# Seven PSUM banks instead of three for the opening units of a cross-attention and expert kernel

## Chip, cores and metric

The kernel runs on one core of a Trainium2 chip. The metric is the device time of one execution in microseconds (us). In what follows PE is TensorE, DVE is VectorE, ACT is ScalarE, POOL is GpSimd, SP is SyncE, and SPq is its queue of DMA issues.

## What is computed

Eight batches of 256 rows attend, in 16 heads, to 1601 rows of a context each; then come a layer norm and a mixture of eight experts (two per row) beside a shared one.

```python
sup = jax.nn.relu(sup_feat @ W_fc.T + b_fc)           # the context's rows
ref = jax.nn.relu(ref_feat @ W_fc.T + b_fc)           # the layer norm of x
q = (ref @ W_q.T + b_q).reshape(bs, N1, G, DG)
k = (sup @ W_k.T + b_k).reshape(bs, -1, G, DG)
aff = jnp.einsum('bqhd,bkhd->bhqk', q, k) * (1.0 / np.sqrt(DG))
p = jax.nn.softmax(aff, axis=-1)
out_h = jnp.einsum('bhqk,bkf->bhqf', p, sup)
attn = jnp.einsum('bqhf,hjf->bqhj', out_h, Wv).reshape(bs, N1, FEAT) + b_v
...
x = x + _L0_xattn_ref(_layernorm(x, axis=-1), ctx_2048, ...)
x = x + _L0_ffn_ref(_layernorm(x, axis=-1), ...)
```

## The kernel before

**Phases.** The attention runs in 32 phases: 8 batches by 4 groups of four heads. In a phase, `pe_transposed_scores` (L520) makes 13 tiles of transposed scores in two large PSUM tiles, `st0` and `st1`, of two banks each; ACT takes their exponential into `prob`, and PE multiplies it with the values into the bank `acc`. Each column of the transposed scores has its maximum subtracted inside the product: row 96 of `qst` holds the negated maxima. So the scores of a phase are computed twice. First come 32 plain scores (`pe_score`, L499), which DVE reduces to maxima (`dve_score`, L776); PE transposes the maxima (`pe_turn_max`, "tm", L508), ACT negates them into `mrow` (L686), and SP sends them by a small DMA into row 96 of `qst` (`sp_max_row`, L994). The first transposed score of a phase waits for that DMA (`row_in`, L522).

**Units.** All other products on PE are *units*: the plain scores ("S"), the layer `fc` of a chunk of the context ("f"), its projections to keys ("p") and values ("v"), their likes for x ("xturn", "xfc", "xp", "xres") and others. The context comes in chunks of 384 or 450 rows, four to a batch, and each chunk has two units of each kind. A unit writes one of three side banks, which another engine then reads out: ACT for "f" (L649), "v" (L682) and the first part of "p" (L670), DVE for the second part of "p" (L772) and for "S" (L781). The units are numbered in the order in which they are issued; the unit n takes bank n % 3, and `bank_free` (L414) makes PE wait until the bank's last unit has been read out. With that count, kept per bank in `side_free`, other engines wait for a unit's evacuation as well (`unit_out`, L411).

**The opening.** Before the phases there is the list `PRE` (L199): 78 units, written out by hand, for five chunks, x of batch 0, the 32 scores of phase 0 and the first eight scores of phase 1. Every engine walks through that list in its order. In the opening the tiles `st0` and `st1` are empty but for 24 transposes of the identity at the start. The scores of phase 0 wait for `qst` (L1357) and, at scores 0, 8, 16 and 24, for the keys of the four chunks of batch 0 (`first_in`): SP copies these straight from `parts` to `kst`, by six DMAs a chunk (`sp_first_keys`, L934). The ends of the opening are: the transpose of the maxima, two "v" units around it, the eight scores of phase 1, and then the body's first transposed scores.

**SP's order in the opening.** For each chunk in turn: the six key DMAs (L940), the two stores of its key parts to HBM (L931), for batch 0 also loads of queries (L967), then the stores of its values (L952, L955). After the third and the fourth chunk come loads of the keys of phase 1 (L973) from HBM, behind a wait for the stores; after the fourth also the loads of the values (L991, L992) and a chunk of the context (L924). The row of maxima (L996) comes last, behind the stores of the fifth chunk.

Of the kernel before, what the change touches and what calls it, by code (L numbers as in the profile page):

```python
# [25 lines left out]
KT = -(-NK // P)  # L26
# [17 lines left out]
FIRST_RANGES = [(0, 384), (384, 384), (768, 384), (1151, 450)]  # L44
SCORES = len(RANGES) * GQ
BANKS = 3


def key_rows(kt):
    return min(P, NK - kt * P)  # L50
# [167 lines left out]
class Unit:  # L218

    def __init__(self, n, later=None):
        self.n, self.later, self.bank = n, later, n % BANKS

    def count(self, value, each):
        return value if self.later is None else value + each * self.later

    def full(self):
        return self.count(self.n + 1, UNITS)

    def out(self):
        return self.count(self.n // BANKS + 1, UNITS // BANKS)

    def free(self):
        return self.count(self.n // BANKS, UNITS // BANKS)


PRE_AT = {u: n for n, u in enumerate([u for u in PRE if u[0] not in NO_BANK])}
PRE_UNITS = len(PRE_AT)
BODY_AT, AT_END = {}, PRE_UNITS  # L240
for _b in range(B):
    for _g in range(GROUPS):
        for _s in range(KT):
            for _kind, _arg in items_of(_b, _g, _s):
                if _kind not in NO_BANK:
                    BODY_AT[_b, _g, _kind, _arg] = AT_END
                    AT_END += 1
UNITS = BODY_AT[2, 0, "p", 0] - BODY_AT[1, 0, "p", 0]
assert UNITS % BANKS == 0, UNITS
LOOP_TO = 6  # L250
assert all(BODY_AT[b, 0, "p", 0] == BODY_AT[1, 0, "p", 0] + UNITS * (b - 1) for b in range(2, LOOP_TO + 1))


def before_unit(u):
    return Unit(PRE_AT[u])


def body_unit(b, at, g, kind, arg):

    n = BODY_AT[at, g, kind, arg]  # L260
    return Unit(n) if isinstance(b, int) else Unit(n, b - at)

# [27 lines left out]
def attention(nc, t, k, x, ctx_t, x1, rows_at, gate_w, gate_up, down, w_at, slot_x, sums):  # L292
# [6 lines left out]
    with ExitStack() as ctx:  # L299
# [3 lines left out]
        def sem(name):  # L303
            return ctx.enter_context(nc.semaphore(name))
# [30 lines left out]
        st = [ctx.enter_context(nc.psum_tensor(f"st{i}", [P, 4 * NQ], F32)) for i in range(2)]  # L335
        acc = ctx.enter_context(nc.psum_tensor("acc", [P, 512], F32))
        side = [ctx.enter_context(nc.psum_tensor(f"side{i}", [P, 512], F32)) for i in range(BANKS)]

        side_full = sem("side_full")
        side_free = [sem(f"side_free{i}") for i in range(BANKS)]  # L340
        raw_in, xin_in = t.raw_in, t.xin_in
        hi_c = sem("hi_c")
        lo_c = sem("lo_c")
# [56 lines left out]
        def known(value):  # L400

            return not (isinstance(value, int) and value <= 0)

        def after(eng, s, value):
            if known(value):
                eng.wait_ge(s, value)
# [113 lines left out]
        def pe_transposed_scores(pe, p, g, s):  # L520
            if s == 0:
                pe.wait_ge(row_in, 16 * (p + 1))  # L522
            after(pe, exp_done, KT * p + s - 1)
            rows, into = key_rows(s), st[(KT * g + s) % 2]
            for i in range(GP):
                mm = pe.matmul(into[0:rows, i * 2 * NQ:(i + 1) * 2 * NQ],  # L526
                               t.kst[0:97, GP * g + i, s * P:s * P + rows],
                               t.qst[0:97, GP * g + i, :], start=True, stop=True)
            mm.then_inc(st_full, 1)
# [368 lines left out]
        def sp_lent_free(sp):  # L898

            b, g = divmod(LENT_FROM - 1, GROUPS)  # L900
            unit_full(sp, body_unit(b, b, g, "S1", SCORES - 1))
            sp.wait_ge(exp_done, KT * (LENT_FROM - 1) + 8)
            sp.wait_ge(mx_done, LENT_FROM + 1)
            parts_stored(sp, PHASES)
            values_stored(sp, PHASES)
            sp.wait_ge(q_out, 16 * B)
# [41 lines left out]
        def sp_store_values(sp, u_val, b, c):  # L948
            tiles, q = chunk_tiles(c), len(CHUNKS) * b + c
            vst, out = vst_of(q), v2_out if second(q) else v_out  # L950
            unit_out(sp, u_val[0])
            sp.dma_start(v_at[b][:, tiles[0][0]:tiles[0][0] + 2, :], vst[:, 0:2, :]).then_inc(out, 16)  # L952
            unit_out(sp, u_val[1])
            for i, (kt, _, rows) in enumerate(tiles[2:]):
                sp.dma_start(v_at[b][0:rows, kt, :], vst[0:rows, 2 + i, :]).then_inc(out, 16)  # L955
# [58 lines left out]
        def resid_unit(b, at):  # L1014

            if at == 0:
                return before_unit(("xres", 0, 0))
            return body_unit(b - 1, at - 1, 1, "xres", 0) if isinstance(b, int) else                 Unit(BODY_AT[1, 1, "xres", 0] - UNITS, b - 1)

        def last_scores(units):  # L1020

# [5 lines left out]
        def body_scores(b, at, g):  # L1027
            return last_scores([body_unit(b, at, g, "S1", n) for n in range(AHEAD, SCORES)])
# [10 lines left out]
        with nc.Block() as block:  # L1039
# [95 lines left out]
            def _(pool):  # L1135
# [22 lines left out]
                def body(b, at):  # L1158
                    for g in range(GROUPS):
# [6 lines left out]
                        if g == 1 and at > 0:  # L1166
                            pool_residual(pool, b, resid_unit(b, at))
# [10 lines left out]
                        if p == 0:  # L1178
                            pool_residual(pool, b, resid_unit(b, at))
# [149 lines left out]
            def _(pe):  # L1329
# [38 lines left out]
                def body(b, at):  # L1368
                    for g in range(GROUPS):
                        p = GROUPS * b + g  # L1370
                        for s in range(KT):
                            pe_transposed_scores(pe, p, g, s)
                            for kind, arg in items_of(at, g, s):
                                if kind == "V":
# [104 lines left out]


def ffn(nc, ident, both, x1, rows_at, w_at, slot_x, out):

    with ExitStack() as ctx:
# [149 lines left out]
        with nc.Block() as block:  # L1633
# [287 lines left out]
            def _(pe):  # L1921
# [92 lines left out]
                def up_half(n, w, dst, o, full, load):  # L2014
                    i, loaded = 0, None
                    for a, part in ((xgh, 0), (xgh, WE), (xgl, 0)):
                        for ck in range(KC):
                            mm = pe.matmul(dst[:, :], a[n % 2][:, ck, :],  # L2018
                                           wall[:, bass.ds(w * W2 + part + ck * 2 * I + o, I)],
                                           start=(i == 0), stop=(i == 3 * KC - 1))  # L2020
                            i += 1
                            if i == 3 and load is not None:
                                loaded = load(n + 1)
                    mm.then_inc(full, 1)
                    return loaded
# [55 lines left out]
def attend(nc, t, k, x, ctx_t, w_fc, b_fc, w_q, b_q, w_k, b_k, w_v, b_v, x1, rows_at, gate_w, gate_up, down, w_at,  # L2081
           slot_x, acc):
    with ExitStack() as ctx:
# [39 lines left out]
        t.xin_in = ctx.enter_context(nc.semaphore("xin_in"))  # L2123
        t.weights, t.w_q, t.b_v = [w_fc, w_k, w_v], w_q, b_v
        attention(nc, t, k, x, ctx_t, x1, rows_at, gate_w, gate_up, down, w_at, slot_x, acc)


# [90 lines left out]
```

## Time and profile before

| | us |
|---|---|
| median of three runs | 1262.87 |
| lowest and highest | 1259.87 and 1264.06 |
| span of the profiled execution, first to last instruction | 1261.2 |
| PE busy in it | 1210.1 |
| DVE busy | 800.7 |
| ACT busy | 689.0 |
| POOL busy | 361.0 |

The page gives the busy time of each engine, 40 slices of the span, the DMA queues, the chain that ended last and the costliest groups of instructions. For a change in the first 82 us its totals say only what the later time is bound by; the opening has to be read in the views by stretch, in the timelines, and in the waits. The profiled execution's own time is told only by its span.

### The profile page before, as it was taken

How to read it: one execution, taken by the hardware profiler on the slowest of the kernel's cores; microseconds unless marked ns; L12 is line 12 of the kernel's file. 1: busy time of each engine (PE TensorE's matmuls, PEld its weight loads, DVE VectorE, ACT ScalarE, POOL GpSimd, SP SyncE). 2: the span in 40 equal slices, each digit the busy share in tenths (PEclk: the TensorE clock that was granted, in tenths of full speed). 3: DMA queues.
4: the chain of work that ended last, by engine and by line, in shares of the span. 5: the costliest groups of instructions: out<-in, count | busy, mean ns of one | idle time of the engine just before them, and what ended most of it. 6: DMA issues, size and time to landing. Idle time of an engine off the chain costs nothing. (4 is left out here: it accounts for less than half of the span.)

```text
span 1261.2 us, 23345 instructions
## 1 busy us (share of the span) xinstructions
PE 1210.1 (96%) x8574; PEld 910.0 (72%) x8574; DVE 800.7 (63%) x1682; ACT 689.0 (55%) x954; POOL 361.0 (29%) x282
## 2 busy tenths in 40 slices
PE   7789999999999999999999999999999997999997
PEld 6667777777777777777777777766556885788885
DVE  4566676777777776767777676777855442444443
ACT  4446666666666666666666666656674222222221
POOL 2103233322332232323232233311202651233332
PEclk8999999999999999999999999999999998999999
DMA  5686566678768666677776666666344939733332
GB/s 146 198 229 182 171 184 172 187 208 217 211 200 236 200 191 205 193 209 217 204 220 188 195 185 172 173 187 154 87 132 174 361 129 352 217 55 51 56 53 37
DMA packets 162284, 224.94 MB, mean 178 GB/s; under 512 B 65583, under 2 KB 132023, under 8 KB 162174
## 3 DMA queue, kind: packets, MB, share of 16 engines
q1 hardware_dynamic: 147998, 191.12, 53.2%
q0 software_dynamic: 9216, 16.46, 6.1%
q10 hardware_dynamic: 4960, 15.86, 3.6%
q8 instruction: 72, 1.18, 0.4%
q14 instruction: 38, 0.31, 0.1%
HBM read 128.40 MB, written 93.58 MB: 176 GB/s over the span
## 5 line engine op out<-in xcount | busy, mean ns | idle before, releaser
L781 DVE TENSOR_REDUCE mx<-side 128x1 f32<-128x400 f32 (+2 forms) x1024 | 535.2, 569 | 145.6 <-PE side L505 133.9
L607 ACT ACTIVATE prob<-st 128x1024 f32<-128x1024 f32 (+1 forms) x416 | 412.9, 1022 | 180.2 <-PE st L526 178.4
L505 PE MATMUL side<-kst,qst 96*128 96x400 f32 (+2 forms) x1024 | 325.8, 377 | 4.0 <-DVE mx L781 2.6
L505 PEld LDWEIGHTS side<-kst,qst 96*128 96x128 f32 x1024 | 186.9, 188 | 114.0 <-issue 42.0
L526 PE MATMUL st<-qst,kst 97*128 97x512 f32 (+1 forms) x832 | 264.7, 400 | 1.1 <-ACT prob L607 0.4
L538 PE MATMUL acc<-prob,v 128*32 128x256 f32 (+1 forms) x3328 | 208.1, 383 | 0.0
L526 PEld LDWEIGHTS st<-qst,kst 97*128 97x128 f32 (+1 forms) x832 | 148.1, 186 | 10.4 <-ACT prob L607 2.3
L814 POOL TENSOR_TENSOR clo<-raw,chi 128x768 fp32r<-128x768 f32 (+1 forms) x32 | 60.8, 1902 | 319.5 <-ACT chi L643 319.5
L538 PEld LDWEIGHTS acc<-prob,v 128*32 128x32 f32 (+1 forms) x3328 | 94.2, 109 | 80.2 <-issue 23.6
L1715 POOL DMA_INDIRECT out<-yg,rows_of x39 | 60.8, 1558 | 163.3 <-DMA out<-yg,rows_of 104.3
L820 POOL TENSOR_TENSOR flo<-fc,fhi 128x768 fp32r<-128x768 f32 (+1 forms) x26 | 49.9, 1918 | 180.1 <-ACT fhi L659 180.1
L1905 ACT ACTIVATE sg<-pg 128x512 f32<-128x512 f32 x39 | 23.3, 598 | 116.4 <-PE pg L2018 106.6
L1826 DVE TENSOR_TENSOR hgl<-pu,hgh 128x512 fp32r<-128x512 f32 x39 | 27.0, 692 | 83.9 <-ACT hgh L1899 82.0
L772 DVE SCALAR_TENSOR_TENSOR parts<-side,bias,parts 128x384 fp32r<-128x384 f32 (+1 forms) x64 | 40.6, 635 | 51.6 <-ACT parts L670 51.6
L847 POOL TENSOR_TENSOR piece<-piece,piece_hi 128x1024 fp32r<-128x1024 f32 x27 | 64.2, 2377 | 2.2
L489 PE MATMUL side<-whi,fhi 128*128 128x256 f32 (+1 forms) x208 | 61.1, 294 | 3.7 <-DVE parts L772 2.1
L649 ACT ACTIVATE fc<-side,bias 128x384 f32<-128x384 f32 (+1 forms) x64 | 38.1, 595 | 48.0 <-PE side L468 41.8
L2018 PE MATMUL pu<-wall,xgs 128*128 x234 | 63.8, 408 | 0.0
L2018 PE MATMUL pg<-wall,xgs 128*128 x234 | 62.2, 400 | 1.1 <-DVE xgs L1804 1.0
L2033 PE MATMUL py<-wall,hgh 128*128 x312 | 51.8, 308 | 8.9 <-DVE hgl L1826 8.9
L489 PE MATMUL side<-wlo,fhi 128*128 128x256 f32 (+1 forms) x208 | 58.4, 281 | 0.0
L489 PE MATMUL side<-whi,flo 128*128 128x256 f32 (+1 forms) x208 | 58.4, 281 | 0.0
(197 smaller groups left out, 1687.5 us busy)
## 6 DMA issues: line engine op xcount, KB each, us to landing
kst<-parts_at SPq DMA_DIRECT2D x90, 400.2 KB, 5.8
parts_at<-parts SPq DMA_DIRECT2D x48, 384.0 KB, 6.6
wall<-w_at ACTq DMA_DIRECT2D x10, 1536.0 KB
w_at<-piece_hi SPq DMA_DIRECT2D x27, 512.0 KB, 6.7
w_at<-piece SPq DMA_DIRECT2D x27, 512.0 KB, 5.9
v<-v_at SPq DMA_DIRECT2D x32, 408.0 KB
raw<-ctx_t SPq DMA_DIRECT2D x24, 384.0 KB, 5.5
piece<-gate_up SPq DMA_DIRECT2D x18, 512.0 KB, 4.7
```

The lines of the kernel that those rows point to most:

```text
L489: mm = pe.matmul(side[u.bank][0:rows, j * D:(j + 1) * D], a[:, k, o:o + rows], wt[:, 2, k, :], start=(n == 0), stop=(n == 3 * KC - 1))
L505: pe.matmul(side[u.bank][:, 0:w], t.qst[0:96, pair, col * P:(col + 1) * P], t.kst[0:96, pair, o:o + w], start=True, stop=True).then_inc(si ...
L526: mm = pe.matmul(into[0:rows, i * 2 * NQ:(i + 1) * 2 * NQ], t.kst[0:97, GP * g + i, s * P:s * P + rows], t.qst[0:97, GP * g + i, :], start ...
L538: mm = pe.matmul(acc[32 * j:32 * j + 32, 0:NQ], t.v[0:rows, g, kt, VS * j:VS * j + 32], prob[0:rows, kt, j * NQ:(j + 1) * NQ], start=(kt = ...
L607: act.activation(prob[0:rows, s, :], st[(KT * g + s) % 2][0:rows, :], ACT.Exp, scale=float(DH) ** -0.5).then_inc(exp_done, 1)
L781: dve.tensor_reduce(mx[:, p % 2, hq, r:r + 1], side[u.bank][:, 0:ranges_of(p)[r][1]], AX.X, ALU.max)\
L814: pool.tensor_tensor(clo[:, :, 0:w], raw[:, :, 0:w], chi[:, :, 0:w].bitcast(F32), ALU.subtract)\
L820: pool.tensor_tensor(flo[:, :, 0:w], fc[:, :, 0:w], fhi[:, :, 0:w].bitcast(F32), ALU.subtract)\
L847: pool.tensor_tensor(piece[:, :].bitcast(F32R), piece[:, :], piece_hi[:, :].bitcast(F32), ALU.subtract)\
L1715: pool.indirect_dma_start(out=out, out_offset=bass.IndirectOffsetOnAxis(ap=rows_of[:, n:n + 1], axis=0), in_=yg[:, n % YG, :], in_offset=N ...
L2018: mm = pe.matmul(dst[:, :], a[n % 2][:, ck, :], wall[:, bass.ds(w * W2 + part + ck * 2 * I + o, I)], start=(i == 0), stop=(i == 3 * KC - 1))
L2033: mm = pe.matmul(py[1][:, 0:D], a[:, f, :], wall[:, bass.ds(w * W2 + part + WD + f * D, D)], start=(i == 0), stop=(i == 3 * FT - 1))
```

## The change

Units of the opening take one of seven banks in turn: the three side banks and the four banks of `st0` and `st1`, which are listed behind them in `side`. The turn is set so that the last three units of the opening fall on the side banks 0, 1 and 2, as they did; the four units ahead of them are the last users of the score banks. The units of the body keep three banks, and count on from the opening's uses of each. The first two transposed scores of phase 0 wait until all opening units in the two banks that they write have been read out. The part of `Unit` that counted for a loop is taken out; the program is written out in full in both versions, so this alters no instruction.

```diff
+SCORE_BANKS = 4
+ALL_BANKS = BANKS + SCORE_BANKS
...
-    def __init__(self, n, later=None):
-        self.n, self.later, self.bank = n, later, n % BANKS
...
+    def __init__(self, n):
+        self.n = n
+        if n < PRE_UNITS:
+            self.bank, self.used = opening_bank(n), len([i for i in range(n) if opening_bank(i) == opening_bank(n)])
+        else:
+            self.bank = (n - PRE_UNITS) % BANKS
+            self.used = opening_uses(self.bank) + (n - PRE_UNITS) // BANKS
 
     def full(self):
+        return self.n + 1
 
     def out(self):
+        return self.used + 1
 
     def free(self):
+        return self.used
+
+
+def opening_bank(n):
+
+    return (n - PRE_UNITS + BANKS) % ALL_BANKS
+
+
+def opening_uses(bank):
+
+    return len([n for n in range(PRE_UNITS) if opening_bank(n) == bank])
...
         side = [ctx.enter_context(nc.psum_tensor(f"side{i}", [P, 512], F32)) for i in range(BANKS)]
+        side += [st[i][:, j * 512:(j + 1) * 512] for i in range(2) for j in range(2)]
 
         side_full = sem("side_full")
-        side_free = [sem(f"side_free{i}") for i in range(BANKS)]
+        side_free = [sem(f"side_free{i}") for i in range(ALL_BANKS)]
...
             if s == 0:
                 pe.wait_ge(row_in, 16 * (p + 1))
             after(pe, exp_done, KT * p + s - 1)
+            if KT * p + s < 2:
+                for bank in (BANKS + 2 * s, BANKS + 2 * s + 1):
+                    pe.wait_ge(side_free[bank], opening_uses(bank))
             rows, into = key_rows(s), st[(KT * g + s) % 2]
```

## Rows read from the trace of the kernel before

**Rows 1.** The page: span, and busy time of each engine.

```profile
span 1261.2 us, 23345 instructions
PE 1210.1 (96%) x8574; PEld 910.0 (72%) x8574; DVE 800.7 (63%) x1682; ACT 689.0 (55%) x954; POOL 361.0 (29%) x282
```

**Rows 2.** By stretch: length, busy PE, PEld, DVE, ACT, POOL, PEclk, DMA share, GB/s.

```profile
38.70:82.00 43.30, 32.05 (x168) 25.44 (x169) 27.17 (x53) 13.68 (x24) 4.34 (x3) 1.00 0.73 211
100.00:1000.00 900.00, 890.60 (x6773) 640.29 (x6770) 640.85 (x1360) 577.13 (x747) 260.31 (x198) 1.00 0.68 194
```

**Rows 3.** PE's waits, 38.7 to 82 us: total, times, longest; the two largest.

```profile
PE side L468 <- DVE parts L772: 5.4, 5, 1.2
PE side L468 <- ACT fc L649: 1.2, 3, 0.5
```

**Rows 4.** PE by stretch: length, busy PE, PEclk, DMA share, GB/s.

```profile
38.78:57.95 19.17, 13.59 (x71) 1.00 0.63 199
57.95:66.96 9.01, 7.29 (x45) 1.00 0.80 238
66.96:76.84 9.88, 7.16 (x39) 1.00 0.95 237
76.84:81.97 5.13, 3.98 (x17) 1.00 0.54 153
```

**Rows 5.** PE's timeline: start, duration, instruction, idle time before and its releaser.

```profile
38.78 0.61 PE L505 MATMUL side<-kst,qst 96*128 96x384 f32 x2 [1.12 <-DMA qst<-q_at]
...
76.84 0.28 PE L511 MATMUL side<-ident,mxr 128*8 128x128 f32 x1
...
81.97 0.63 PE L526 MATMUL st<-qst,kst 97*128 97x512 f32 x2
```

**Rows 6.** SP's timeline: start and duration of DMA issues, count.

```profile
28.65 3.78 SPq L940 DMA_DIRECT2D kst<-parts  x6
...
57.41 3.84 SPq L940 DMA_DIRECT2D kst<-parts  x6
61.29 1.09 SPq L931 DMA_DIRECT2D parts_at<-parts  x2
...
65.72 0.79 SPq L955 DMA_DIRECT2D v_at<-vst  x2
66.63 1.26 SPq L973 DMA_DIRECT2D kst<-parts_at  x3
...
78.64 0.73 SPq L996 DMA_DIRECT2D qst<-mrow  x1
```

**Rows 7.** DMAs issued at 51.4, 60.5, 61.9, 78.3, 80.4: count, KB, us to landing.

```profile
kst<-parts SPq DMA_DIRECT2D x1, 48.0 KB, 3.0
...
kst<-parts SPq DMA_DIRECT2D x1, 56.1 KB, 2.2
...
parts_at<-parts SPq DMA_DIRECT2D x1, 449.0 KB, 3.6
...
v_at<-vst SPq DMA_DIRECT2D x1, 136.0 KB, 1.9
...
kst<-parts_at SPq DMA_DIRECT2D x1, 400.2 KB, 7.2
```

**Rows 8.** DMA by stretch: length, PEclk, DMA share (1 is all engines), GB/s.

```profile
65.50:66.50 1.00, 1.00 0.06 22
...
68.00:76.00 8.00, 1.00 1.08 275
...
78.50:80.00 1.50, 1.00 0.77 277
```

**Rows 9.** PE by stretch, columns of rows 4: the clock's two low spells.

```profile
14.20:21.10 6.90, 5.30 (x21) 0.51 0.22 66
82.50:85.90 3.40, 3.40 (x13) 0.50 1.02 214
```

**Rows 10.** The row of maxima on ACT, 70 to 140 us, by its line.

```profile
L689 ACT ACTIVATE mrow<-side x3: 248/266/267, 77.5 to 136.0; 8x128 fp32r<-8x128 f32 x3
```

More of the change, by code:

```diff
@@ L218 @@
 class Unit:
-    def __init__(self, n, later=None):
-        self.n, self.later, self.bank = n, later, n % BANKS
-    def count(self, value, each):
-        return value if self.later is None else value + each * self.later
+    def __init__(self, n):
[5 more added lines that the diff above has]
+            self.used = opening_uses(self.bank) + (n - PRE_UNITS) // BANKS
     def full(self):
-        return self.count(self.n + 1, UNITS)
+        return self.n + 1
     def out(self):
-        return self.count(self.n // BANKS + 1, UNITS // BANKS)
+        return self.used + 1
     def free(self):
-        return self.count(self.n // BANKS, UNITS // BANKS)
+        return self.used
[3 more added lines that the diff above has]
+    return len([n for n in range(PRE_UNITS) if opening_bank(n) == bank])
 PRE_AT = {u: n for n, u in enumerate([u for u in PRE if u[0] not in NO_BANK])}
@@ L247 @@
                     AT_END += 1
[L248 to L251, printed above, removed]
 def before_unit(u):
@@ L258, in body_unit @@
 def body_unit(b, at, g, kind, arg):
-    n = BODY_AT[at, g, kind, arg]
-    return Unit(n) if isinstance(b, int) else Unit(n, b - at)
+    return Unit(BODY_AT[at, g, kind, arg])
 def ranges_of(p):
@@ L1017, in resid_unit @@
                 return before_unit(("xres", 0, 0))
-            return body_unit(b - 1, at - 1, 1, "xres", 0) if isinstance(b, int) else                 Unit(BODY_AT[1, 1, "xres", 0] - UNITS, b - 1)
+            return body_unit(b - 1, at - 1, 1, "xres", 0)
         def last_scores(units):
```

## The prediction

> **What bounds the kernel now.** I read the page's totals first, then the busy time by stretch, then who ends TensorE's waits in the opening, then SyncE's queue and the DMA engines. TensorE (PE) is busy 96% of the span [rows 1], and 99% of the long middle: 890.6 of 900 us, at full clock [rows 2]. So whatever the opening gives up arrives undiminished at the end, as long as the middle stays as it is: every phase follows the one before it on PE. The opening is different. From 38.7 us, where the first score runs, to 82 us, where the first transposed score runs, PE is busy 32.05 of 43.30 us and VectorE (DVE) 27.17 [rows 2]. No engine is full there. The waits of PE name DVE and ScalarE (ACT): 5.4 us behind `parts`, 1.2 us behind `fc` and so on [rows 3]. These are not data that PE needs; they are evacuations of the unit three places back, whose bank the next unit wants. That is the stall at which the change aims.
>
> Three other things have to be read before that idle time is counted as gain. First, where the waits lie: 19.17 - 13.59 = 5.6 us between the first score of phase 0 and its 17th, 9.01 - 7.29 = 1.7 us from there to the 25th, 9.88 - 7.16 = 2.7 us from there to the transpose of the maxima, and 5.13 - 3.98 = 1.2 us behind it: 11.2 us in all [rows 4]. Second, SyncE's queue: it issues one DMA after another, six of them for each chunk's keys, nearly without a pause from 28.65 to 62.4 us [rows 6], and the scores wait for those keys. Third, the DMA engines: from 68 to 76 us they are full (share 1.08) [rows 8].
>
> **The change, part by part.**
>
> *Seven banks, up to the first score.* The first score waited for `qst` from HBM and began at 38.78 [rows 5]. That load is issued by SyncE behind the first keys' stores, at a place that no bank sets. PE comes there earlier by the stall of one unit and waits longer: gain 0.
>
> *First to 17th score.* Without its 5.6 us of waits PE is at the 17th score at 57.95 - 5.6 = 52.3 [rows 4]. That score needs all six key DMAs of the third chunk; the last is issued at 51.4 and lands 3.0 us later, at 54.4 [rows 7]. SyncE's place there is set by its own issuing, not by PE. So the 17th score runs at 54.4, 3.5 us earlier than now, and 2.1 us of the waits come back under another name.
>
> *17th to 25th score.* 7.3 us of PE work [rows 4] lead to 61.7. The keys of the fourth chunk are issued from 57.41 to 61.25 [rows 6]; the last of the six goes out at 60.5 and lands after 2.2 us, at 62.7 [rows 7]. The 25th score runs there: 66.96 - 62.7 = 4.3 us earlier.
>
> *25th score to the row of maxima.* 7.2 us of PE work [rows 4] lead to the transpose of the maxima at 69.9, against 76.84 [rows 5]. DVE must reduce the last eight scores first; that is within its present pace (27.17 of 43.30 us busy, [rows 2]). The row is issued 78.64 - 76.84 = 1.8 us behind the transpose [rows 5, 6], because two value stores stand ahead of it in SyncE's queue: 71.7.
>
> *The row's transfer, which decides.* The first transposed score of phase 0 waits for this row. Its landing is not in the rows; the value store issued at 78.3, just ahead of it, landed after 1.9 us, at 80.2 [rows 7], into an empty queue, so the row came at about 80.5. PE was 1.5 us later still (81.97, [rows 5]), with the eight scores of phase 1 that waited for their banks. With seven banks these eight end by some 73 us and the row comes last. But the queue is not empty at 71.7. Ahead of the row are the key loads, value loads, the raw chunk and the key stores that keep the DMA engines full from 68 to 76 [rows 8]. These move up only by what releases them: SyncE issues the key loads at 66.63, just behind the value stores at 65.72, which waited for ACT's evacuation [rows 6]; without that wait it needs the stores issued at 61.29 to 62.4 to have landed, and the last of them took 3.6 us from 61.9, to 65.5 [rows 7]. So the full stretch moves up by 1.1 us, to end at 74.9; the value stores' bytes move from the stretch 66.5 to 68 into the idle 65.5 to 66.5 (share 0.06), which may give another 0.5. I take 74.7. Behind it come the two last value stores, 1.5 x 0.77 = 1.15 us of DMA time (78.5 to 80 us, [rows 8]), and the row some 0.6 us after their bytes (80.5 against 79.9): 76.5, and the first transposed score at 76.6 against 81.97. Gain: 5.4 us.
>
> *Added waits.* PE waits for the evacuation of the four score banks ahead of the first two transposed scores of phase 0. The last users of those banks are the second to fifth of the eight scores. Behind these waits everything on PE is queued, and ACT's exponentials with it. Now DVE takes from 78.2 to 83 us for the eight and a chunk's low part beside them; shifted by the 6.9 us of the transpose, the fifth is reduced before 75. The row at 76.5 covers it: cost 0. Were that cover gone, they would cost up to the time at which DVE is done, 76.1, less than PE's arrival at 73: 3 us at most. DVE also waits on seven counts instead of three at the last maximum; all are its own, and the cover there is the 4 us between the row's issue and the queue's end.
>
> *The clock.* At 82.5 to 85.9 the granted clock was 0.50, after PE's thin stretch from 78 on; the other spell in the opening, 14.2 to 21.1, came with a longer idle time, and PE worked 5.30 us at half speed in it against 3.40 in the later one [rows 9]. After the change PE idles about 3.6 us ahead of the first transposed score. Bounds for what that costs: below nothing, if the clock does not fall at all (gain of 3.4/2 = 1.7 us), and (5.3 - 3.4)/2 = 1.0 us of loss if it goes as in the earlier spell. I take the loss, as the idle time is nearer to that spell's. Half speed behind the idle times at 52 and 61 us is covered by the row's wait.
>
> *Sum.* 5.4 - 1.0 = 4.4 us. The page gives the profiled execution only by its span, 1261.2 us, 1.7 under the median of the three runs and within them; the gain is taken off the median: 1262.9 - 4.4 = 1258.5 us.
>
> **A rule beside the rows.** The rows say that 5.6 us of stalls before the 17th score shrink to 3.5 us of gain, and 11.2 us in all to 5.4 [rows 4, 7]. The Trainium skill, page "Perfetto Trace Analysis", section "Matmul Optimizations", asks that all eight PSUM banks be used for the most instruction-level parallelism. By that rule alone every bank wait is gain; it is the third rival below.
>
> **Rivals.**
>
> 1. *The row is later in the queue than I think.* Under load, a DMA issued at 80.4 took 7.2 us to land [rows 7]. Issued at 71.7 the row would then land at 78.9: gain 3.0 - 1.0 = 2.0, 1260.9 us. For it: share above 1 in that stretch. Against it: that DMA is a key load of 400 KB. It is also the case in which the change hardly does what it says.
>
> 2. *The row is not held.* If small transfers pass the full stretch, it lands 1.9 us after 71.7, some 73.7 us; PE then idles little, and the clock behaves as now: gain 8.2, 1254.7 us. Against it: the loads and stores ahead of it share SyncE's queue.
>
> 3. *All bank waits go:* 11.2 us, 1251.7 us. This needs keys at 52.3 us that land at 54.4 [rows 7], which speaks against it.
>
> 4. *Slower: the clock stays low.* Place: phase 0's first matmuls, after the new idle time. Price: each us at half speed costs 0.5 us of PE work, and PE is full there. It decides from 3.4 + 2 x 5.4 = 14.2 us of half speed on. Lasting one phase, 29 us (three rows of maxima from 77.5 to 136.0, [rows 10]), it gives (29 - 3.4)/2 - 5.4 = +7.4 us, 1270.3. Against it: the longer spell in the opening ended within 6.9 us, under steady work [rows 9].
>
> **How the numbers follow.** Forecast 0.56, rival 1: 0.22, rival 2: 0.15, rival 3: 0.03, rival 4: 0.04. A measurement here tells about 0.3%, 3.8 us, from no change, so 1259.1 us is the border. The forecast's own bounds are 76.2 to 77.4 us for the row and -1.7 to 1.0 for the clock, some 1256.5 to 1259.5; about 0.39 of its 0.56 lies beyond the border. Faster: 0.39 + 0.15 + 0.03 = 0.57. Within: 0.17 + 0.22 = 0.39. Slower: 0.04. The range takes in the forecast and most of rivals 1 and 2: 1254.5 to 1261.8 us; it leaves out rivals 3 and 4 and a tenth of the rest.
>
> **What would show it.** Right: PE's waits behind `parts`, `fc` and `vst` gone between 38 and 82 us; waits of several us at the 17th and 25th score that DMAs of keys end; the transpose of the maxima near 70; the first transposed score near 76.6, ended by the row's DMA; a granted clock of 0.50 behind it for three to six us; the middle unchanged in length. Wrong: a first transposed score later than 79 or before 74.5, bank waits that remain because DVE falls behind, or a middle that takes the gain back.

## The result

The changed kernel takes 1258.76 us (median of 20 executions; 1254.23 to 1262.95) against 1264.05 for the kernel before (20 executions; 1259.87 to 1269.17): a ratio of 0.9955, 95% interval 0.9944 to 0.9966, so 4.3 to 7.1 us faster. A second comparison, on another occasion, gave 0.9952 (0.9934 to 0.9969). The forecast was 1258.5.

The profile after, first its totals (span; busy time of each engine), which answer to [rows 1], and the long middle, which answers to the second line of [rows 2]:

```profile
span 1257.1 us, 23346 instructions
PE 1209.2 (96%) x8574; PEld 914.6 (73%) x8574; DVE 800.8 (64%) x1682; ACT 689.8 (55%) x954; POOL 360.6 (29%) x282
```

```profile
100.00:1000.00 900.00, 891.07 (x6780) 641.47 (x6780) 640.57 (x1359) 576.67 (x746) 261.20 (x200) 1.00 0.68 195
```

The middle is what it was, 891.07 us of PE work in 900, against 890.60. What can be located of the gain lies in the opening. All waits of PE in it, from 30 to 84 us (total, times, longest), and PE's timeline at the five waits between 38 and 79 us (start, duration, instruction, idle time before and its releaser):

```profile
PE st L538 <- DMA qst<-mrow: 5.4, 1, 5.4
PE side L514 <- DMA qst<-q_at: 2.1, 1, 2.1
PE side L514 <- DMA kst<-parts: 2.0, 1, 2.0
PE st L514 <- DMA kst<-parts: 0.9, 1, 0.9
PE side L477 <- DVE flo L752: 0.3, 1, 0.3
```

```profile
38.46 0.91 PE L514 MATMUL side<-kst,qst 96*128 96x384 f32 x2 [2.15 <-DMA qst<-q_at]
53.42 0.61 PE L514 MATMUL st<-kst,qst 96*128 96x384 f32 x2 [0.93 <-DMA kst<-parts]
59.27 0.45 PE L477 MATMUL side<-fhi,whi 128*128 128x384 f32 x1 [0.27 <-DVE flo L752]
62.55 0.74 PE L514 MATMUL side<-kst,qst 96*128 96x450 f32 x1 [1.96 <-DMA kst<-parts]
78.57 0.76 PE L538 MATMUL st<-qst,kst 97*128 97x512 f32 x1 [5.42 <-DMA qst<-mrow]
```

Not one wait for a bank is left; [rows 3] has no successor. What is left are DMAs: the queries ahead of the first score, the keys ahead of the 17th and the 25th, and the row of maxima ahead of the first transposed score. The first transposed score runs at 78.57 instead of 81.97 [rows 5], and ACT's row of maxima of phase 1, which says when phase 0's work is through, at 103.68 instead of 106.58 (timelines, before and after):

```profile
106.58 0.27 ACT L689 ACTIVATE mrow<-side 8x128 fp32r<-8x128 f32 x1 [0.88 <-PE side L511]
```

```profile
103.68 0.27 ACT L701 ACTIVATE mrow<-side 8x128 fp32r<-8x128 f32 x1 [0.88 <-PE side L520]
```

By stretch (length, busy PE, granted clock, DMA share, GB/s), cut at the same four events as [rows 4]:

```profile
38.46:53.42 14.96, 13.95 (x71) 0.89 0.56 171
53.42:62.55 9.13, 6.90 (x44) 1.00 0.82 241
62.55:70.64 8.09, 7.97 (x38) 0.79 1.02 277
70.64:78.57 7.93, 2.51 (x16) 0.85 1.11 298
```

The 5.6, 1.7 and 2.7 us of idle time in the first three have become 1.0, 2.2 and 0.1; the fourth, 1.2 us before, has grown to 5.4. The granted clock shows something that was not there: it was 1.00 in all four stretches before [rows 4], and is 0.89, 0.79 and 0.85 in three of them now. It stands at either 1.00 or 0.50; a mean between the two tells that a part of the stretch was at 0.50.

SP's queue (start, duration, line, count) where it answers to [rows 6], and the landing times of the DMAs issued at 51.4, 60.5, 69.4, 71.2 and 72.1 (KB, us):

```profile
56.52 4.58 SPq L952 DMA_DIRECT2D kst<-parts  x6
61.14 1.09 SPq L943 DMA_DIRECT2D parts_at<-parts  x2
...
63.05 1.83 SPq L967 DMA_DIRECT2D v_at<-vst  x2
65.39 1.26 SPq L985 DMA_DIRECT2D kst<-parts_at  x3
...
72.51 0.73 SPq L1008 DMA_DIRECT2D qst<-mrow  x1
73.34 1.32 SPq L985 DMA_DIRECT2D kst<-parts_at  x3
74.71 2.76 SPq L979 DMA_DIRECT2D qst<-q_at  x6
```

```profile
kst<-parts SPq DMA_DIRECT2D x1, 48.0 KB, 1.9
...
kst<-parts SPq DMA_DIRECT2D x1, 56.1 KB, 2.0
...
parts_at<-parts SPq DMA_DIRECT2D x1, 384.0 KB, 7.2
...
v_at<-vst SPq DMA_DIRECT2D x1, 272.0 KB, 6.1
...
v_at<-vst SPq DMA_DIRECT2D x1, 136.0 KB, 5.9
```

The keys of the fourth chunk are issued within 1 us of where they were: SP had no bank to wait for. The value stores that took 1.9 us in an empty queue [rows 7] now take 6. The row, issued at 72.51, ends PE's wait at 78.57, 6.1 us later. When it landed in the kernel before is not in the profile: it was issued at 78.64, and PE did not wait for it at 81.97, so it took at most 3.3 us; the prediction put it at 1.9. The two last lines of the queue are loads for a later phase, which SP issues right behind the row while it is under way.

### The profile page after: what moved, and what is told of

It reads as the page before. It is cut to its first block and busy times, and to the rows that moved or that the text cites. A ratio compares the mean times of both kernels' runs of the same rounds, so it can differ in the third digit from the quotient of the medians.

```text
span 1257.1 us, 23346 instructions
## 1 busy us (share of the span) xinstructions
PE 1209.2 (96%) x8574; PEld 914.6 (73%) x8574; DVE 800.8 (64%) x1682; ACT 689.8 (55%) x954; POOL 360.6 (29%) x282
## 5 line engine op out<-in xcount | busy, mean ns | idle before, releaser
L793 DVE TENSOR_REDUCE mx<-side 128x1 f32<-128x402 f32 (+2 forms) x1002 | 523.8, 570 | 141.9 <-PE side L514 130.5
L514 PE MATMUL side<-kst,qst 96*128 96x402 f32 (+2 forms) x1002 | 319.9, 378 | 5.9 <-DMA qst<-q_at 2.1
L514 PEld LDWEIGHTS side<-kst,qst 96*128 96x128 f32 x1002 | 183.4, 188 | 114.1 <-issue 42.0
L538 PEld LDWEIGHTS st<-qst,kst 97*128 97x128 f32 (+1 forms) x832 | 148.2, 186 | 15.7 <-issue 7.0
L784 DVE SCALAR_TENSOR_TENSOR parts<-side,bias,parts 128x384 fp32r<-128x384 f32 (+1 forms) x57 | 36.3, 636 | 44.2 <-ACT parts L682 44.2
L2045 PEld LDWEIGHTS py<-wall,hgh 128*128 128x128 f32 x312 | 43.0, 190 | 16.7 <-issue 16.4
L661 ACT ACTIVATE fc<-side,bias 128x384 f32<-128x384 f32 (+1 forms) x58 | 34.6, 596 | 37.5 <-PE side L477 31.8
L498 PE MATMUL side<-whi,fhi 128*128 128x256 f32 (+1 forms) x184 | 53.9, 293 | 0.0
L498 PE MATMUL side<-wlo,fhi 128*128 128x256 f32 (+1 forms) x184 | 51.6, 281 | 0.0
```

The lines of the kernel that those rows point to most:

```text
L498: mm = pe.matmul(side[u.bank][0:rows, j * D:(j + 1) * D], a[:, k, o:o + rows], wt[:, 2, k, :], start=(n == 0), stop=(n == 3 * KC - 1))
L514: pe.matmul(side[u.bank][:, 0:w], t.qst[0:96, pair, col * P:(col + 1) * P], t.kst[0:96, pair, o:o + w], start=True, stop=True).then_inc(si ...
L538: mm = pe.matmul(into[0:rows, i * 2 * NQ:(i + 1) * 2 * NQ], t.kst[0:97, GP * g + i, s * P:s * P + rows], t.qst[0:97, GP * g + i, :], start ...
L793: dve.tensor_reduce(mx[:, p % 2, hq, r:r + 1], side[u.bank][:, 0:ranges_of(p)[r][1]], AX.X, ALU.max)\
L2045: mm = pe.matmul(py[1][:, 0:D], a[:, f, :], wall[:, bass.ds(w * W2 + part + WD + f * D, D)], start=(i == 0), stop=(i == 3 * FT - 1))
```

## The experiments

Two theories stood against each other on the main point, what sets the end of the opening now: the row's place in SP's queue (what stands ahead must go first), or the load on the DMA engines themselves. Beside them stood the clock, the number of banks, and SP's issuing. The table puts the runs side by side: start of the first score, and from there to score 17, score 25, the transpose of the maxima, the issue of their row, the first transposed score, and phase 1's row of maxima on ACT (all read from the timelines; us). Each row is one profiled execution; for e1, e2, e4 and e7 it is the shortest of the executions behind the median below, for a_after and e9 the longest, so a difference of an us or two between two rows is not yet one between the kernels.

| kernel | first score | 17th | 25th | transpose | row issued | first transposed score | phase 1's row |
|---|---|---|---|---|---|---|---|
| before | 38.8 | 19.2 | 28.2 | 38.1 | 39.9 | 43.2 | 67.8 |
| before, second profile (b_before) | 37.9 | 20.4 | 29.5 | 39.4 | 41.2 | 44.5 | 69.1 |
| changed | 38.5 | 15.0 | 24.1 | 32.2 | 34.1 | 40.1 | 65.2 |
| changed, second profile (a_after) | 37.3 | 14.7 | 24.1 | 30.9 | 33.7 | 39.9 | 65.9 |
| e1: 7 banks, row by ACT's queue | 37.0 | 14.7 | 24.1 | 30.9 | 31.5 | 38.2 | 63.4 |
| e2: 3 banks, row by ACT's queue | 38.4 | 19.2 | 28.2 | 38.1 | 39.1 | 44.6 | 68.8 |
| e3: 4 banks | 37.8 | 15.8 | 24.1 | 31.4 | 33.6 | 39.9 | 65.5 |
| e4: 7 banks, warm PE | 38.1 | 15.2 | 23.7 | 30.4 | 33.0 | 38.8 | 61.9 |
| e5: 7 banks, loads behind the row | 37.9 | 14.9 | 24.1 | 33.5 | 35.3 | 37.4 | 61.8 |
| e6: e5, row by ACT's queue | 38.3 | 15.9 | 24.5 | 31.2 | 31.8 | 35.9 | 61.6 |
| e7: 3 banks, loads behind the row | 38.4 | 19.2 | 28.2 | 38.1 | 39.9 | 43.2 | 67.8 |
| e8: e6, warm PE | 38.0 | 14.8 | 24.2 | 33.6 | 34.3 | 38.4 | 62.9 |
| e9: e6, phase 1's loads later | 37.2 | 12.3 | 19.6 | 26.3 | 26.9 | 32.7 | 59.2 |
| e10: e9, warm PE | 37.9 | 12.4 | 19.5 | 26.2 | 26.8 | 33.5 | 57.5 |

And the times (medians, and ratios to the kernel before in the same comparison):

| kernel | us | before | ratio, 95% interval |
|---|---|---|---|
| e1 | 1254.88 | 1261.50 | 0.9952 (0.9938 to 0.9967) |
| e2 | 1263.36 | 1261.50 | 1.0016 (0.9996 to 1.0036) |
| e3 | 1258.40 | 1261.50 | 0.9972 (0.9959 to 0.9985) |
| e4 | 1256.94 | 1261.50 | 0.9962 (0.9943 to 0.9981) |
| a_after | 1256.49 | 1261.94 | 0.9952 (0.9934 to 0.9969) |
| e5 | 1254.97 | 1261.94 | 0.9938 (0.9913 to 0.9962) |
| e6 | 1255.58 | 1261.94 | 0.9941 (0.9919 to 0.9963) |
| e7 | 1262.79 | 1261.94 | 0.9997 (0.9984 to 1.0009) |
| b_before | 1262.66 | 1262.15 | 0.9999 (0.9985 to 1.0012) |
| e8 | 1253.02 | 1262.15 | 0.9918 (0.9898 to 0.9939) |
| e9 | 1250.99 | 1262.15 | 0.9901 (0.9885 to 0.9917) |
| e10 | 1250.51 | 1262.15 | 0.9901 (0.9880 to 0.9922) |

**e1, the row by ACT's queue.** In the changed kernel, ACT issues the first row itself, right behind the copy that makes it; SP's line for it goes.

```diff
                         act_max_row(act, before_unit((kind, q, arg)), 0)
+                        unit_out(act, before_unit((kind, q, arg)))
+                        act.dma_start(t.qst[96:97, 0:GP, :].rearrange("p a n -> p (a n)").bitcast(F32),
+                                      mrow[:, :].bitcast(F32)).then_inc(row_in, 16)
...
-                sp_max_row(sp, before_unit(("tm", 0, 0)), 0)
```

> Seven banks; the first row of maxima is sent by ACT's queue instead of SP's. Theory (the row waits in SP's queue behind transfers that were issued before it, and that wait alone sets the end of the opening): issued at about 72, behind nothing, it lands near 74; DVE's last reductions and the eight scores end by 76; the first transposed score runs at 74 to 75 instead of 78.6, and the time is 3 to 4 us below the changed kernel's, ratio to the kernel before about 0.992 to 0.993. Rival (the 16 DMA engines are full, whatever the queue): it lands at 77 to 78.5 again, ratio 0.995 to 0.996. Rival (PE's own pace or the clock sets the end): the first transposed score is early, and phase 1's row of maxima on ACT is not earlier than 103.7.

ACT's queue and PE's wait (timeline), and the DMA engines from 66 to 75 us (length, clock, share, GB/s):

```profile
68.49 1.23 ACTq L1239 DMA_DIRECT2D qst<-mrow  x1
...
75.21 1.19 PE L538 MATMUL st<-qst,kst 97*128 97x512 f32 x2 [4.32 <-issue]
```

```profile
66.00:75.00 9.00, 0.89 1.12 280
```

Issued on a queue that held nothing else, the row was used 6.7 us later. (The view names no releaser of that wait; DVE had reduced the scores in the score banks by 73.4, so the row is what is left.) So the first theory falls: its place in SP's queue is not what costs. The rival that named the engines is right in kind, but not in its number: the row was not held to a fixed end of the full stretch. It was issued 2.2 to 2.6 us earlier (31.5 against 33.7 to 34.1) and used 1.7 to 1.9 us earlier (38.2 against 39.9 to 40.1). Phase 1's row is 1.8 to 2.5 us earlier in the profile, against the third rival; in the time nothing of this shows: the ratio is that of the changed kernel, and not the 0.992 to 0.993 of the theory.

**e2, the same with three banks.** The diff is that of e1, on the kernel before.

> The kernel before, with three banks, and the first row of maxima by ACT's queue. Theory: no change beyond 0.3%, since the row was there at about 80.5 and the first transposed score ran at 82.0, behind the eight scores that waited for their banks: 0.997 to 1.003. Rival (the row's place in the queue was a bound of its own already before): 1 us or more faster, first transposed score at 81 or earlier.

No gain: 1.0016, as the theory said. PE has no wait for the row in this profile, and the eight scores still waited for their banks. The row becomes a bound only when the banks no longer are. The first transposed score came even 1.4 us later than before, at 44.6 behind the first: issuing the row keeps ACT for 1.23 us, its readout of the value unit starts 1.6 us behind its copy into `mrow` instead of 0.3, and PE waits 1.2 us for that bank.

**e3, four banks.**

```diff
-SCORE_BANKS = 4
+SCORE_BANKS = 1
...
-                for bank in (BANKS + 2 * s, BANKS + 2 * s + 1):
+                for bank in range(BANKS + 2 * s, min(BANKS + 2 * s + 2, ALL_BANKS)):
```

> Four banks instead of seven in the opening: the three side banks and the first of the score banks. Theory (PE is ahead of the keys at scores 17 and 25 and of the row, so it needs only part of the waits gone): some bank waits of about 0.3 us come back, keys still end the waits at scores 17 and 25, the first transposed score runs at 78 to 79.5, ratio 0.995 to 0.9975. Rival (each bank gives its part of the gain): a quarter of it, first transposed score near 81, ratio about 0.999.

PE's waits from 37.9 to 84 us:

```profile
PE st L538 <- DMA qst<-mrow: 3.8, 1, 3.8
PE side L514 <- DMA qst<-q_at: 2.1, 1, 2.1
PE side L514 <- DMA kst<-parts: 1.1, 1, 1.1
PE side L514 <- DVE mx L793: 0.9, 1, 0.9
PE side L477 <- DVE flo L752: 0.3, 1, 0.3
PE side L477 <- DVE mx L793: 0.2, 1, 0.2
```

One bank more does nearly all of it: 1.1 us of bank waits come back, and the last wait is shorter by 1.6. The first transposed score is at 39.9, as with seven. So up to that score not each bank gives a part; with one more PE goes on while ACT and DVE read out a unit, and then DMAs are waited for (at the 25th score; at the 17th, which runs 0.8 to 1.1 us later than with seven, there is no wait). The ratio, 0.9972, lies at the upper end of what was expected; its interval overlaps that of the changed kernel (0.9944 to 0.9966), so whether the other three banks are worth the 2 us between the two ratios is not shown.

**e4, warm PE.** Ahead of the first transposed score, PE transposes the identity 24 times into the empty bank `acc`.

```diff
                 pe.wait_ge(set_done, 6)
+                for _ in range(24):
+                    pe.transpose(acc[:, 0:P], t.ident[:, :], t.ident[:, :])
```

> Seven banks, and 24 transposes of the identity into the empty bank acc, ahead of the first transposed score, where PE waits 5.4 us for the row. The 24 at the start of the kernel took 5.4 us. Theory (the low clock behind that wait costs half of the 4.4 us that PE then works in it): the granted clock stays 1.00 from 72 to 90, phase 1's row of maxima on ACT comes 1.5 to 2.2 us earlier than 103.7, ratio 0.993 to 0.9945. Rival (low clock is covered by ACT or DVE in phase 0): clock 1.00 and no gain, 0.995 to 0.996. If the transposes outlast the wait, the first transposed score moves from 78.6 to 79 or later and eats part of it.

PE's clock in this run, and in the changed kernel at the low spell (length, busy PE, clock, DMA share, GB/s):

```profile
72.00:77.00 5.00, 1.75 (x17) 1.00 1.11 293
77.00:90.00 13.00, 12.67 (x69) 1.00 1.04 252
```

```profile
76.15:82.95 6.80, 4.38 (x14) 0.50 1.05 222
```

The clock stayed high, and from the first transposed score to phase 1's row of maxima it took 23.1 us against 25.1 in the changed kernel: 2.0 us, half of the 4.4 us that PE had worked at half speed. So the spell's price is shown in the profile. In the time it is not: 0.9962, where 0.993 to 0.9945 was expected, against 0.9952 to 0.9955 for the changed kernel. The 24 transposes took 2.79 us here (timeline), not the 5.4 expected, and left 3.25 us of waiting, through which the clock stayed high all the same.

**a_after, the changed kernel again.**

> The changed kernel once more, to stand beside the others on one chip: ratio 0.9944 to 0.9966 to the kernel before; first transposed score about 40 us after the first score, row of maxima landing 5.8 to 6.0 us after its issue.

As expected, 0.9952 and the first transposed score 39.9 us behind the first score; the row took 6.2 us from its issue, a little more than expected. Here the low spell fell between the 17th and the 25th score (52.7 to 56.2 us) and none behind the 25th, so PE came to the transpose earlier (30.9 against 32.2). That gave next to nothing: the row was issued at 33.7 instead of 34.1, because SP needed 2.1 us to issue the two value stores ahead of it, and the idle time ahead of the first transposed score grew to 6.5 us.

**e5, the loads behind the row.** SP issues the row of maxima first and then the last keys and the values of the phases ahead and the raw chunk.

```diff
-                    if q == 3:
-                        parts_stored(sp, 4)
-                        sp_load_keys(sp, 0, 1, 768, NK, next_in[1])
-                        sp_load_values(sp, 0, 0)
-                        sp_load_chunk(sp, FIRST_CHUNKS + 1, *divmod(FIRST_CHUNKS + 1, len(CHUNKS)))
                 sp_max_row(sp, before_unit(("tm", 0, 0)), 0)
+                parts_stored(sp, 4)
+                sp_load_keys(sp, 0, 1, 768, NK, next_in[1])
+                sp_load_values(sp, 0, 0)
+                sp_load_chunk(sp, FIRST_CHUNKS + 1, *divmod(FIRST_CHUNKS + 1, len(CHUNKS)))
```

> Seven banks; SP issues the last key loads of phase 1, the value loads and the raw chunk behind the row of maxima instead of ahead of it. Theory (full DMA engines make the row's transfer 6 us long, whatever its queue): the row lands 2 to 3 us after its issue, the first transposed score runs about 36 to 37 us after the first score instead of 40, the time is 2.5 to 4 us below the changed kernel's. Rival (the loads themselves are due): the first transposed score is early, but PE then waits for the deferred keys at the ninth score of phase 1, and the time is that of the changed kernel within 1 us. Rival (the row is slow for a reason of its own, such as the time that a small SBUF to SBUF copy takes beside working engines): still 6 us.

SP's row, PE's wait (timelines), and the DMA engines from 70 to 75.5 us:

```profile
73.23 0.71 SPq L1008 DMA_DIRECT2D qst<-mrow  x1
...
75.27 0.71 PE L538 MATMUL st<-qst,kst 97*128 97x512 f32 x2 [1.39 <-DMA qst<-mrow]
```

```profile
70.00:75.50 5.50, 1.00 0.26 82
```

With the DMA engines at a share of 0.26 (0.38 in the row's own 2 us), the same row from the same queue takes 2.0 us. Beside e1 that settles the cause of the 6 us: it is the load on the DMA engines, and what this edit takes out of that stretch makes it: the loads, and the key stores, which go out at 64.4 instead of 68.8 now that no loads stand ahead of them. Not settled is how much of it is bulk issued ahead of the row and how much bulk issued behind it (see below, on the row's transfer). A low spell of the clock from 61.4 on delayed the transpose (33.5), and yet the first transposed score came 2.5 us earlier than in the changed kernel. The deferred keys were in time: PE has no wait for them at the ninth score of phase 1. The time, 1254.97, is 1.5 us below that of a_after, not 2.5 to 4, and the interval overlaps the changed kernel's.

**e6, both.** e1 and e5 together; SP waits for the row's landing ahead of the loads.

> Seven banks, the row of maxima by ACT's queue, and the same loads issued by SP only when the row has landed. Theory: the row is issued some 31 us after the first score and lands 2 to 3 us later; DVE's eight reductions and the second and fourth score bank then set the first transposed score, 34 to 35 us after the first score; 4.5 to 6.5 us below the changed kernel's time if the deferred keys come in time. Rival (the loads are due): a wait of 2 us or more at the ninth score of phase 1 that takes back most of it.

```profile
70.13 1.23 ACTq L1239 DMA_DIRECT2D qst<-mrow  x1
...
74.20 0.70 PE L538 MATMUL st<-qst,kst 97*128 97x512 f32 x2 [1.66 <-DVE mx L793]
```

Now the wait that the change added is seen: the row is there, and PE waits 1.66 us until DVE has reduced the scores in the score banks. The row had landed by 72.71, when SP, which waits for it, issues the loads: 2.6 us at most. The first transposed score is at 35.9, an us later than expected. The expected 4.5 to 6.5 us did not come: the ratio, 0.9941, is not told from e5's nor from the changed kernel's. In the profile phase 1's row is 3.6 to 4.3 us earlier than in the changed kernel; in the time it is 0.9 us.

**e7, the loads behind the row with three banks.** e5's diff on the kernel before.

> The kernel before, with three banks, and the loads issued behind the row of maxima. Theory: with three banks the queue is empty when the row is issued and the eight scores come last, so nothing is gained: 0.998 to 1.003, or slower by up to 2 us where the deferred keys are waited for. Rival (the order of the loads is worth something by itself): 0.997 or less.

0.9997, and the same stretch from the first score to the first transposed one as before, 43.2 us. So the order of the loads is worth nothing as long as banks are short.

**b_before, the kernel before again.**

> The kernel before once more, for a second profile of it: ratio 0.999 to 1.001; first transposed score 43.2 us after the first score, phase 1's row of maxima on ACT 67.8 us after the first score, as in its first profile. If the changed kernel's gain of some 5 us over many executions came from the opening alone, the changed kernel's 65.2 to 65.9 us would be all but 2 to 2.6 us of it; what is left must then lie ahead of the first score or vary from execution to execution.

A ratio of 0.9999, but not the same profile: 44.5 us to the first transposed score. Its clock and that of the first profile in the same stretch:

```profile
45.90:49.20 3.30, 3.25 (x14) 0.50 0.46 138
```

```profile
45.90:49.20 3.30, 2.01 (x14) 1.00 0.66 184
```

The same kernel met a low spell in one execution and not in the other, and with three banks nothing covers it: 14 matmuls kept PE for 3.25 instead of 2.01 us, and the first transposed score came 1.3 us later behind the first score. (On the clock of the whole execution it is 0.4 us, as the first score ran 0.9 us earlier.)

**e8, e6 with warm PE** (ten transposes as in e4).

> The row of maxima by ACT's queue, the loads behind its landing, and ten transposes of the identity into acc ahead of the first transposed score (2.2 us at the pace of the 24 at the kernel's start). Theory (clock and row are separate prices): the granted clock stays 1.00 behind the first transposed score, phase 1's row of maxima 59.5 to 60.5 us after the first score against 61.6 without the transposes; ratio 0.991 to 0.994. Rival (DVE's reductions set phase 0's start): same time as without them, 0.994.

0.9918, and the clock is high behind the first transposed score; but phase 1's row is at 62.9, not at 60, because a low spell from 61.5 on held the transpose back to 33.6. PE waited 0.6 us more for DVE's reductions behind the transposes. So it neither shows nor refutes that the two prices add.

**e9, phase 1's loads later**, on top of e6.

```diff
                         sp_load_x(sp, 1, before_unit(("xres", 0, 0)))
-                        sp_load_queries(sp, 0, 1)
-                    if q == 2:
+                    if q == 3:
+                        sp_load_queries(sp, 0, 1)
                         parts_stored(sp, 2)
                         sp_load_keys(sp, 0, 1, 0, 768, next_in[0])
```

> As the kernel with the row by ACT's queue and the loads behind it, and besides SP issues the six loads of phase 1's queries and its first three key loads behind the fourth chunk's keys instead of ahead of them. Theory (SP's issuing holds scores 17 and 25): the waits for keys at both scores go, score 17 runs at 13.6 to 14.2 us behind the first and score 25 at 20.9 to 21.8 instead of 24.5, the transpose of the maxima 2 to 3 us earlier, at 28 to 29; first transposed score near 33; ratio 0.990 to 0.992. Rival (DVE is the next bound): score 25 early, but the transpose of the maxima only 0 to 1.5 us earlier.

PE's waits from 30 to 84 us:

```profile
PE side L514 <- DMA qst<-q_at: 2.2, 1, 2.2
PE side L514 <- issue: 2.1, 1, 2.1
PE side L477 <- DVE flo L752: 0.3, 1, 0.3
PE side L520 <- DVE mxr L800: 0.3, 1, 0.3
PE side L477 <- DVE mx L793: 0.3, 1, 0.3
PE st L538 <- DVE mx L793: 0.2, 1, 0.2
```

The waits for keys at scores 17 and 25 are gone; against the two profiles of the changed kernel score 25 comes 4.5 us earlier and the transpose 4.6 to 5.9, more than expected. SP's issuing was what held them, and DVE, the rival, was not the next bound. The moved loads are now waited for ahead of phase 1's first score, 2.1 us: the last of them is issued at 62.9 and lands after 3.7 us, at 66.6, and the score runs at 66.71 (the view names no releaser there). The time is 0.9901 (0.9885 to 0.9917), below the changed kernel's interval: faster than both kernels.

**e10, e9 with warm PE.**

> The same with ten transposes of the identity ahead of the first transposed score. Theory: 1 to 2 us below the kernel without them, as the clock stays high; ratio 0.989 to 0.991. Rival (transposes delay the first transposed score as much as the clock gives back): within 0.5 us of it.

The theory's premise did not hold: behind PE's wait ahead of phase 1's first score the granted clock was already 0.50 from 68.3 us on, before the transposes began. It was back at 1.00 from 71.7, against a low spell from 66.4 to 76.6 in e9. In the profile the first transposed score is 0.8 us later than in e9 and phase 1's row 1.7 us earlier; in the time, 1250.51 against 1250.99 us, the two can't be told apart.

## Why the prediction was right, and where it was not

*What bounds the kernel, and the carrying through.* Right. From phase 1's to the last phase's row of maxima it takes 828.0 us before, 827.5 after, and 827.0 to 827.4 in all other profiles. What the opening gives up arrives.

*First score.* Right in kind: its wait for `qst` grew from 1.12 to 2.15 us and it ran at 38.46 instead of 38.78.

*17th and 25th score.* Right. Predicted 54.4 and 62.7, found 53.42 and 62.55, both ended by key DMAs, and e9 shows that SP's issuing set them. The 17th was earlier, as the last of its keys took 1.9 us instead of 3.0. The waits were 0.9 and 2.0 us (2.2 and 0.8 in a_after), not several us.

*Transpose and issue of the row.* Predicted 69.9 and 71.7, found 70.64 and 72.51. PE worked at half speed from 62.5 to 65.9:

```profile
62.50:65.90 3.40, 3.35 (x10) 0.50 1.02 372
```

From the 25th score to the transpose it took 8.1 us, against 6.7 in a_after without a spell there. The prediction had said: "Half speed behind the idle times at 52 and 61 us is covered by the row's wait." Nearly so: from the 25th to the first transposed score it took 16.0 us with the spell, and 15.8 (a_after), 15.7 (e3) and 15.1 (e4) without one. The cover is in part another than the one that was meant, a fixed end of the full stretch: the row's landing moves in large part with its issue (e1), but SP's own issuing took up most of what the transpose had lost.

*The row's transfer.* This is the term that was mis-sized. The full stretch was to move up by 1.1 to 1.6 us, and the row to come 4.8 us behind its issue; it came 6.1 us behind it, about halfway to the 7.2 of the first rival. The loads and stores ahead of it were issued 1.2 us or more earlier than before, and the DMA engines were loaded to a mean share of 1.06 from 65.5 on (with a dip to 0.45 between 66.5 and 67) instead of full from 68 on [rows 8], with the value stores that used to come later now among their work. But they did not empty: the last key store landed at 69.4 + 7.2 = 76.6, the two value stores at 77.3 and 78.0, and the share stayed above 1 up to the first transposed score:

```profile
65.50:76.00 10.50, 0.98 1.06 268
76.00:78.57 2.57, 0.53 1.11 263
```

The prediction counted only what is issued ahead of the row. From 65.39 on that was 2.7 MB by the sizes in the DMA view (three key loads of 208 KB, 425 KB of values, a chunk and two key stores of 384 KB each, 408 KB of value stores); in the 13.1 us of these two lines 3.5 MB were moved. Up to 0.2 MB of that may be value stores issued before. So, by an estimate from these numbers, 0.6 to 0.8 MB of the loads that SP issues behind the row, from 73.34 on, were moved before the row had landed: at the 267 GB/s of these 13 us some 2 to 3 us, for which the prediction had no term. Loads behind the row do not make the 6 us by themselves: in the kernel before three of them follow it after 0.8 us, and it took at most 3.3 us. No run holds back only the loads behind the row, so the two shares are not told apart. The prediction also took "ahead in the queue" for the cause; e1 and e5 show that it is the load. First transposed score: 78.57 instead of 76.6, a gain of 3.4 instead of 5.4 us.

*Added waits.* Right: no cost in the changed kernel. e6, which takes the row's wait away, shows what it covered: 1.7 us, within the 3 that were given.

*The clock.* Right in sign and, over two profiles, in size. In the first PE worked 4.38 us at half speed behind the first transposed score against 3.40 [rows 9], which is 0.5 us more loss, not 1.0. The second profile of the changed kernel took 25.9 us from there to phase 1's row, against 24.6 before: 1.3. The idle time ahead of it was 5.4 to 6.5 us instead of the 3.6 that had been worked out.

*The sum.* By phase 1's row of maxima the profile shows 106.58 - 103.68 = 2.9 us, and the span 4.1; the sum said 4.4; many executions say 4.3 to 7.1. The two second profiles give 106.98 against 103.14, 3.8 us. So about 3 to 4 us of the gain is shown in the opening. The rest is not located. A part may be the low spells that hit the opening in some executions, which cost the kernel with three banks their full price (b_before) and the changed kernel little (0.2 to 0.9 us in the profile with a spell behind the 25th score); that is argued from single profiles, not shown over many. That the forecast time was met within 0.3 us is luck in part: one term was 2 us too high, 1 to 2 us of the gain are not located and stand nowhere in the sum, and the gain was taken off a median of 1262.87, where the kernel before measured 1264.05 beside the changed one.

*The rivals.* Rival 1 (row late) came nearly true in the row's landing, 78.57 against 78.9, but not in the time. Rival 2 (row not held) is false with these loads and true without them (e5). Rival 3, all bank waits as gain, is false: the bank waits among the 11.2 us went, and 3.4 us were gained at the first transposed score; e3 has the same with four banks instead of seven. The Trainium skill, page "Perfetto Trace Analysis", section "Matmul Optimizations", asks that all eight PSUM banks be used; up to that score no run here shows more from seven than from four. Rival 4 is false: the spell behind the first transposed score ended at 82.95.

## What to carry to other kernels

Before counting a buffer wait as gain, follow each point of the stretch to its next latest releaser; here SP's issuing of keys, and then a 4 KB DMA, took the place of 11 us of bank waits and kept two thirds of them up to the first transposed score. One spare bank did there what four did. A small transfer on the path of the whole kernel should not be issued into a stretch in which bulk loads keep the DMA engines full: moving the bulk behind its landing, the row to a free queue, and phase 1's loads out of the keys' way (e9) was worth as much again as the banks. Only with all three is the time clear of the changed kernel's.

## What was not expected of the hardware

A 4 KB copy within SBUF took 2.0 us with the DMA engines at a share of 0.38 while it was under way (e5), and 5.8 to 6.7 us with them at 1.10 to 1.13 (five profiles), alike from SP's queue, with ten DMAs issued in the 8 us ahead of it, and from ACT's queue with none. Low spells of the granted clock fell on different places of the opening in two executions of one program (45.9 to 49.2 us in one profile of the kernel before and not in the other). 24 transposes took 5.38 us at the start of the kernel before (4.23 in the changed kernel's profile) and 2.79 us later on in e4, each at a granted clock of 1.00; why is open.
